# Moving the decoder's weights, the first scores and the loads of x and rows in a four-stage conditioned layer stack

## The chip, the cores and the metric

One core of one Trainium2 chip runs one program. The metric is the device time of that program in microseconds (us). The engines are TensorE (PE in the rows; its weight loads are PEld), VectorE (DVE), ScalarE (ACT), GpSimd (POOL) and SyncE (SP, which here only issues DMAs). Each engine works through its own list of instructions in order; semaphores tie the lists together. SP and ACT each have a hardware DMA queue of their own (q1 and q10 in the profile), and both queues run on the same 16 DMA engines.

## The reference

x is 32 batches of 256 positions by 256 features, f32, with a condition vector of 128 per batch. Four residual layers follow each other, each with weights that the batch's condition scales:

```python
x = x + _L0_cond_ref(x, cond_512, ...)   # down to 64, relu, up to 256; plus its own input
x = x + _L1_cond_ref(x, cond_512, ...)   # modulated 256x256 linear, demodulated, clipped to +-256
x = x + _L2_cond_ref(x, cond_512, ...)   # modulated keys; per position a 16x16 softmax over heads; modulated output
x = x + _L3_cond_ref(x, cond_512, ...)   # weight = (cond @ W_dec + b_dec) @ V, W_dec: 128 x 7710
```

In L2 queries, keys and values are the same matrix kx, and the attention is between the 16 heads of one position: `scores = einsum("bnhd,bnjd->bnhj", kx, kx) / 4`, softmax over j, `out = einsum("bnhj,bnjd->bnhd", A, kx)`. L3 needs the product of the condition and W_dec, 3.9 MB of weights that are read once.

## The kernel before

A batch is 128 partitions by 512 (two halves of 256 features by 256 positions). The 32 batches run as a software pipeline: step i works on several batches at once, so that TensorE always has something. In step i TensorE does, in this order, `down` of batch i+4 (line 354, with `l3_in` of batch i-2), the scores of batch i+1 (line 415), the output projection of batch i-1 (line 447), `attend` of batch i (line 428), `up` of batch i+4 (line 375), the keys of batch i+3 (line 403), a transpose `turn` of batch i (line 437) and `l1` of batch i+4 (line 391). The steps i = -4 to -1 fill the pipeline and have functions of their own, `fill(i, j)`, one on each engine; the order of the calls in `fill` and `step` is the order of that engine's instructions.

What the steps of the prediction touch:

- Decoder. W_dec is loaded into `wds` in two halves. ACT issues the first in the setup (line 514) and the second in `fill(-3)` (line 686). TensorE's `decoder(0)` (line 329) runs in `fill(-2)` and `decoder(1)` at the end of step 0; VectorE's `turn_decoder` (line 921) takes the products out of PSUM.
- Keys of a batch. VectorE adds the bias (`take_keys`, line 955), transposes into `ct` (`turn_keys`, line 963) and into `vt` (`turn_values`, line 970). There is one `ct`. SP issues four DMAs `bk<-ct` (line 250) that lay the keys on diagonals; the scores wait for these, and the next batch's `turn_keys` waits for them too, because they read `ct`. SP then issues `v_dram<-vt` (line 256) and, for the batch before, four DMAs `bv<-v_dram` (line 263).
- Softmax. VectorE's maximum and subtraction (lines 975 and 980), ACT's exponential (line 637), VectorE's sum and reciprocal (985, 990), GpSimd's product (760), VectorE's transpose (995), ACT's masks (630); after `attend`, VectorE's `turn_attended` (1001), which TensorE's `turn` waits for.
- Square roots. ACT's `root(0)` and `root(1)` (line 539) feed the demodulations of L1 and of the output projection. Exponential and square root do not stand in one activation table: a load of a table (`ACT_TABLE_LOAD`) stands wherever ACT goes from one to the other.
- x and rows. A batch's input `xin<-xT` (256 KB) and its row of scales `bc<-rows_dram` (448 KB) are issued by SP for batches 0 to 3 (lines 230 to 242; the rows of 0 and 1 come another way) and by ACT for batches 4 to 31 (lines 544 and 551, in `loads(i + 6, ...)` behind the store of batch i-2, line 555). Their buffers are free when x1 of batch b-2 (line 943), and `wk`, `wd` and `wu` of batch b-2 have been made.

SP's order for b = 1 to 31 is: keys of b, values back of b-1, values out of b.

## Time and profile before

| | |
|---|---|
| runs shown | 381.69, 379.41, 380.76 us; median 380.76 |
| the profiled execution's own time | 381.52 us |
| its span, first to last instruction | 379.7 us (1.82 us lie around it) |
| busy in the span | PE 94%, weight loads 71%, DVE 74%, ACT 75%, POOL 68% |
| mean granted TensorE clock | 0.979 of full speed |
| DMA | 62.6 MB, 165 GB/s; q1 (SP) 24.9% and q10 (ACT) 25.7% of 16 engines |

The profile is one execution. Times in its rows are microseconds from the span's start. A row of the timeline gives start, duration, engine, line, operation, output and inputs, shape, the number of instructions merged, and in brackets the idle time of the engine before it with what ended it. "SPq" and "ACTq" are those engines' sequencers, here their issues of DMAs. The granted clock has two levels, 1.00 (2.4 GHz) and 0.50 (1.2 GHz).

### The profile page before, as it was taken

To read this page: it belongs to the slowest core of one execution; us is meant where nothing else is said; L and a number is where in the kernel's file an instruction comes from. 1 tells how busy PE (TensorE), PEld (TensorE's weight loads), DVE (VectorE), ACT (ScalarE), POOL (GpSimd) and SP (SyncE) were. 2 spreads that over 40 slices of the span, in tenths; PEclk is the share of its full clock that TensorE was granted. 3 is DMA by queue.
4 is the path that set the end of the run, shared out by engine and by line. 5 is a ranking of instruction groups with operands and counts; after the bars stand their busy time and mean duration, and the time that the engine had idled before them with its cause. 6 is when DMAs were issued, how large, how long until landed. Compare 5 with 4: busy or idle time off the path is not lost.

```text
span 379.7 us, 14907 instructions
## 1 busy us (share of the span) xinstructions
PE 356.6 (94%) x5714; PEld 271.1 (71%) x5714; DVE 280.0 (74%) x422; ACT 286.4 (75%) x599; POOL 257.4 (68%) x291
## 2 busy tenths in 40 slices
PE   3999779999999999999999999989999989999875
PEld 3565656777777877767777777777777767787652
DVE  0674879788888778876878888768888876887621
ACT  2735394988888888896888888688889886877852
POOL 6653485877788877775878777777877776742321
PEclk9999678999999999999999999999999999999998
DMA  7649354355455555555556555445555655333311
GB/s 227 249 149 307 124 159 161 99 173 172 160 170 175 181 172 190 190 188 170 166 179 190 182 181 169 138 140 188 190 188 190 183 166 170 105 113 107 121 57 55
DMA packets 44632, 62.60 MB, mean 165 GB/s; under 512 B 6780, under 2 KB 23674, under 8 KB 44314
## 3 DMA queue, kind: packets, MB, share of 16 engines
q10 hardware_dynamic: 13104, 32.85, 25.7%
q1 hardware_dynamic: 31466, 28.86, 24.9%
q8 instruction: 46, 0.75, 0.9%
q14 instruction: 16, 0.13, 0.1%
HBM read 36.41 MB, written 16.89 MB: 140 GB/s over the span
## 4 chain that ended last, share of the span: by engine, by line
PE 83%; issue 4%; DMA 3%; DVE 3%; ACT 2%; ACTq 2%; POOL 1%; SPq 1%; POOLq 0%; DVEq 0%
PE ps_k L403 17%; PE ps_k L447 14%; PE ps L391 13%; PE ps_g L428 8%; PE ps_f L375 8%; PE ps_g L415 8%; PE ps_h L354 7%; PE ps_g L437 4%; DMA bk<-ct 2%; PE ps_g L380 2%; DMA cols<-columns 1%; ACTq L551 1%; PE ps_h L359 1%; PE ps_h L281 1%; POOL wk L774 1%
## 5 line engine op out<-in xcount | busy, mean ns | idle before, releaser
L774 POOL TENSOR_TENSOR wk<-w3s,bc 128x512 f32<-128x512 f32 x28 | 35.6, 1272 | 56.8 <-ACT pa L572 56.8
L403 PE MATMUL ps_k<-wk,x 128*128 128x256 f32 x256 | 67.3, 408 | 3.0 <-POOL x L748 1.9
L447 PE MATMUL ps_k<-su,wo 128*128 128x256 f32 x256 | 64.0, 391 | 1.1 <-ACT wo L609 1.1
L403 PEld LDWEIGHTS ps_k<-wk,x 128*128 128x128 f32 x256 | 48.2, 198 | 19.6 <-issue 13.9
L391 PE MATMUL ps<-x,w 128*128 128x256 f32 x256 | 61.5, 384 | 0.0
L748 POOL TENSOR_TENSOR x<-x,yc 128x512 f32<-128x512 f32 x32 | 41.1, 1284 | 17.8 <-DVE yc L949 17.8
L447 PEld LDWEIGHTS ps_k<-su,wo 128*128 128x128 f32 x256 | 45.9, 189 | 9.3 <-ACT wo L609 1.3
L391 PEld LDWEIGHTS ps<-x,w 128*128 128x128 f32 x256 | 47.4, 194 | 6.0 <-issue 0.5
L415 PE MATMUL ps_g<-bk,km 128*32 128x64 f32 x2048 | 45.0, 222 | 0.9 <-DMA bk<-ct 0.9
L760 POOL TENSOR_TENSOR su<-su,sinv 128x512 f32<-128x512 f32 x32 | 33.6, 1050 | 17.1 <-DVE sinv L990 17.1
L630 ACT ACTIVATE am<-pt,pair 128x512 f32<-128x512 f32 x64 | 42.7, 717 | 0.0
L622 ACT ACTIVATE y<-ps,cols,pa 128x256 f32<-128x256 f32 x64 | 32.7, 561 | 13.0 <-PE ps L391 9.0
L563 ACT ACTIVATE km<-ct,odd 128x512 f32<-128x512 f32 x64 | 42.4, 715 | 0.0
L415 PEld LDWEIGHTS ps_g<-bk,km 128*32 128x32 f32 x2048 | 37.9, 111 | 6.2 <-issue 1.3
L642 ACT COPY su<-ps_g 128x512 f32<-128x512 f32 x32 | 18.7, 586 | 30.0 <-PE ps_g L437 29.9
L767 POOL TENSOR_TENSOR x<-x,su 128x512 f32<-128x512 f32 x32 | 35.0, 1092 | 9.2 <-ACT su L648 9.2
L985 DVE TENSOR_REDUCE ssum<-su 128x32 f32<-128x512 f32 x32 | 21.9, 686 | 24.2 <-ACT su L637 24.2
L380 PE MATMUL ps_g<-rr,vms 34*128 34x256 f32 x128 | 36.9, 404 | 2.9 <-issue 1.5
L428 PEld LDWEIGHTS ps_g<-bv,am 128*32 128x32 f32 x2048 | 30.1, 110 | 12.9 <-issue 12.9
L375 PE MATMUL ps_f<-hid,wu 64*128 64x256 f32 x128 | 37.4, 410 | 1.9 <-issue 1.9
L963 DVE STREAM_TRANSPOSE ct<-kx 128x512 f32<-128x512 f32 x32 | 34.2, 1069 | 6.8 <-DMA bk<-ct 4.8
L428 PE MATMUL ps_g<-bv,am 128*32 128x64 f32 x2048 | 35.2, 220 | 2.4 <-issue 2.4
(111 smaller groups left out, 721.3 us busy)
## 6 DMA issues: line engine op xcount, KB each, us to landing
bc<-rows_dram ACTq DMA_DIRECT2D x28, 448.0 KB, 4.9
bk<-ct SPq DMA_DIRECT2D x128, 64.0 KB
v_dram<-vt SPq DMA_DIRECT2D x32, 256.0 KB, 2.7
bv<-v_dram SPq DMA_DIRECT2D x128, 64.0 KB, 2.5
outT<-su ACTq DMA_DIRECT2D x32, 256.0 KB, 2.1
xin<-xT ACTq DMA_DIRECT2D x28, 256.0 KB, 3.3
su<-wdec ACTq DMA_DIRECT2D x1, 1935.0 KB, 10.5
su<-wdec ACTq DMA_DIRECT2D x1, 1920.0 KB, 8.5
```

Of the source, the lines that this page charges most:

```text
L375: mm = pe.matmul(ps_f[:, c * S:(c + 1) * S], wu[:, c * P:(c + 1) * P], hid[:, :], start=True, stop=True, skip_group_check=True)
L380: mm = pe.matmul(ps_l[:, c * S:(c + 1) * S], vms[LOWP, c * P:(c + 1) * P], rr[LOWP, :], start=True, stop=True, skip_group_check=True)
L391: mm = pe.matmul(ps_1[:, o * S:(o + 1) * S], w1[:, c, o * P:(o + 1) * P], x1[:, c * S:(c + 1) * S], start=(c == 0), stop=(c == C - 1), ski ...
L403: mm = pe.matmul(ps_k[:, a * D:(a + 1) * D], x2[:, slot, c * S + a * P:c * S + (a + 1) * P], wk[:, par, c, :], start=(c == 0), stop=(c == ...
L415: mm = pe.matmul(ps_s[32 * c:32 * c + 32, m * NQ * H:(m + 1) * NQ * H], km[:, 2 * H * g:2 * H * (g + 1)], bk[:, slot, :, H * g:H * g + H], ...
L428: mm = pe.matmul(ps_a[32 * q:32 * q + 32, m * NC * DH:(m + 1) * NC * DH], am[:, 2 * H * g:2 * H * (g + 1)], bv[:, slot, :, DH * v:DH * v + ...
L447: mm = pe.matmul(ps_o[:, o * S:(o + 1) * S], wo[:, par, c, o * P:(o + 1) * P], ot[:, c * S:(c + 1) * S], start=(c == 0), stop=(c == C - 1) ...
L563: ins = act.activation(km[:, :].rearrange("p (u x h) -> p x u h", x=2, h=H)[:, x], ct[:, :].rearrange("p (u h) -> p u h", h=H), ACT.Copy, ...
L630: ins = act.activation(am[:, :].rearrange("p (u x h) -> p x u h", x=2, h=H)[:, x], pt[:, :].rearrange("p (u h) -> p u h", h=H), ACT.Copy, ...
L748: pool.tensor_tensor(x2[:, slot, :], x1[:, :], yc[:, :], ALU.add).then_inc(x2_ready, 1)
L767: pool.tensor_tensor(x3[:, par, :], x2[:, slot, :], zz, ALU.add).then_inc(x3_ready, 1)
L774: pool.tensor_tensor(wk[:, par, :, :], wks[:, :, :], bc[:, par, R_DK:R_DK + D].unsqueeze(1).to_broadcast([P, C, D]), ALU.mult).then_inc(wk ...
```

## The change

ACT loads each half of W_dec with four DMAs instead of one, and the second half already in `fill(-4)`. TensorE does the first scores of the fill before `up`. VectorE's order in the fill changes: the maximum and the subtraction of a softmax stand first, `turn_decoder(0)` stands first in `fill(-2)` instead of last, the variance of the output projection is taken in `fill(-4)` and its demodulation in `fill(-3)` (it stood at the end of step 0); ACT's `root(1)` moves from `fill(-1)` to `fill(-3)`. The loads of x and rows of batches 4 to 31 go from ACT to SP, ahead of the keys of batch b-3.

```diff
@@ SP
-            for b in (2, 3):
+            def load(b, par):
                 after(sp, x1_ready, b - 2)
-                sp.dma_start(xin[:, b - 2, :], xT[b]...).then_inc(x_in[b - 2], 16)
+                sp.dma_start(xin[:, par, :], xT[b]...).then_inc(x_in[par], 16)
+
+                if b >= 4:
+                    after(sp, wk_ready, b - 2)
                 after(sp, wd_ready, b - 2)
                 after(sp, wu_ready, b - 2)
-                sp.dma_start(bc[:, b - 2, :], rows_dram[b:b + 1, :]...).then_inc(bc_in[b - 2], 16)
+                sp.dma_start(bc[:, par, :], rows_dram[b:b + 1, :]...).then_inc(bc_in[par], 16)
+
+            load(2, 0)
+            load(3, 1)
...
             for b in range(1, B):
+                if b + 3 < B:
+                    load(b + 3, (b + 1) % 2)
                 keys_to_diagonal(b, b % 2)
                 values_to_diagonal(b - 1, (b - 1) % 2)
                 values_out(b, b % 2)
@@ TensorE
             def decoder(c):
-                pe.wait_ge(ld_wdec[c], 16)
+                pe.wait_ge(ld_wdec[c], 16 * 4)
...
                 if i == -2:
                     decoder(0)
+                if has(i + 1):
+                    scores(i + 1, (j + 1) % 2)
                 up_and_l3_out(i + 4, i - 2)
-                if has(i + 1):
-                    scores(i + 1, (j + 1) % 2)
@@ ScalarE
+            def load_decoder(c):
+                ends = [c * P * K + n * 32 * K for n in range(4)] + [P * K if c == 0 else (D + 1) * K]
+                for at, end in zip(ends, ends[1:]):
+                    act.dma_start(wds[:, at:end], wdec[:, at:end]).then_inc(ld_wdec[c], 16)
...
-            act.dma_start(wds[:, 0:P * K], wdec[:, 0:P * K]).then_inc(ld_wdec[0], 16)
+            load_decoder(0)
...
-            (load_x, load_bc and loads are gone)
...
             def fill(i, j):
...
                 make_w1(i + 4)
+                if i == -3:
+                    root(1, SU_VARO)
                 if i == -4:
+                    load_decoder(1)
                     root(0, SU_VAR1)
...
-                if i == -3:
-                    act.dma_start(wds[:, P * K:], wdec[:, P * K:]).then_inc(ld_wdec[1], 16)
                 if i == -1:
-                    root(1, SU_VARO)
                     mask_probs(0)
-                if i >= -2:
-                    loads(i + 6, j % 2)
... (and in step)
-                loads(i + 6, j % 2)
@@ VectorE
             def fill(i, j):
+                if i == -2:
+                    turn_decoder(0)
+                if has(i + 1):
+                    softmax_max(i + 1)
+                    softmax_shift(i + 1)
                 make_x1(i + 4, j % 2)
                 if i == -4:
                     first_demodulation()
                 if has(i + 1):
-                    softmax_max(i + 1)
-                    softmax_shift(i + 1)
-                    output_variances()
-                make_wk(i + 4, j % 2)
-                if has(i + 1):
                     softmax_sum(i + 1)
                     softmax_inverse(i + 1)
+                make_wk(i + 4, j % 2)
+                if has(i + 1):
+                    turn_probs(i + 1)
                 if has(i + 3):
                     take_keys(i + 3)
+                if i == -1:
+                    clip(i + 4)
+                if has(i + 3):
                     turn_keys(i + 3, (j + 1) % 2)
-                clip(i + 4)
+                if i == -3:
+                    output_demodulation()
+                if i < -1:
+                    clip(i + 4)
                 if i == -4:
                     rows_of_pairs()
-                if has(i + 1):
-                    turn_probs(i + 1)
+                    output_variances()
                 if has(i + 3):
                     turn_values(i + 3, (j + 1) % 2)
-                if i == -2:
-                    turn_decoder(0)
... (and in step)
-                if isinstance(i, int) and i == 0:
-                    output_demodulation()
```

## Rows read from the trace of the kernel before

**Rows 1.** Stretches: us, busy and count of each engine, granted clock, DMA share, GB/s
```profile
100.00:330.00 230.00, 226.13 (x3947) 176.71 (x3949) 184.02 (x270) 192.35 (x404) 176.09 (x202) 1.00 0.54 173
...
36.20:39.40 3.20, 1.44 (x29) 1.04 (x33) 0.35 (x1) 2.80 (x6) 0.00 (x0) 1.00 0.74 273
39.40:46.20 6.80, 5.73 (x65) 4.64 (x54) 6.73 (x11) 1.26 (x4) 3.54 (x5) 0.50 0.41 118
49.60:53.00 3.40, 1.37 (x66) 1.28 (x67) 2.46 (x4) 3.37 (x9) 3.40 (x3) 1.00 0.75 226
53.00:59.90 6.90, 6.90 (x19) 5.16 (x18) 4.92 (x8) 4.74 (x9) 5.20 (x7) 0.51 0.40 111
```
**Rows 2.** Timeline of the fill: first keys, the second half's load and what waits
```profile
28.03 0.35 ACTq L686 DMA_DIRECT2D su<-wdec  x1
...
39.05 1.06 DVE L963 STREAM_TRANSPOSE ct<-kx 128x512 f32<-128x512 f32 x1 [4.84 <-DMA bk<-ct]
39.06 1.69 PE L415 MATMUL ps_g<-bk,km 128*32 128x64 f32 x64 [0.91 <-DMA bk<-ct]
39.96 0.41 DVE L949 TENSOR_SCALAR yc<-y 128x512 f32<-128x512 f32 x1
41.22 1.88 DVE L921 STREAM_TRANSPOSE pb_all<-ps_g 128x960 f32<-128x960 f32 x1
41.82 3.75 PE L403 MATMUL ps_k<-wk,x 128*128 128x256 f32 x8 [1.07 <-issue]
```
**Rows 3.** DMA issues: output and input, queue, count, KB each, median us to landing
```profile
bc<-rows_dram ACTq DMA_DIRECT2D x28, 448.0 KB, 4.9
...
su<-wdec ACTq DMA_DIRECT2D x1, 1935.0 KB, 10.5
```
**Rows 4.** Timeline from the end of the fill to the decoder's second half
```profile
45.37 2.31 PE L391 MATMUL ps<-x,w 128*128 128x256 f32 x8
48.77 0.43 DVE L949 TENSOR_SCALAR yc<-y 128x512 f32<-128x512 f32 x1 [0.15 <-ACT y L622]
52.71 1.28 ACT L637 ACT_TABLE_LOAD   x1
54.67 0.69 DVE L985 TENSOR_REDUCE ssum<-su 128x32 f32<-128x512 f32 x1 [2.58 <-ACT su L637]
55.66 1.00 DVE L1001 STREAM_TRANSPOSE su<-ps_g 128x512 f32<-128x512 f32 x1
60.71 0.52 DVE L864 RECIPROCAL su<-su 128x64 f32<-128x64 f32 x1
61.13 1.82 PE L329 MATMUL ps_g<-su,cond 128*32 128x480 f32 x16
62.35 0.43 DVE L949 TENSOR_SCALAR yc<-y 128x512 f32<-128x512 f32 x1
```
**Rows 5.** Waits in 100 to 330 us: engine, waited for, us in total, times, longest
```profile
PE ps_k L403 <- POOL x L748: 1.9, 2, 1.1
```
**Rows 6.** One line's issues on ACT: count, ns min/median/max, first and last start
```profile
L551 ACTq DMA_DIRECT2D bc<-rows_dram x28: 339/368/1990, 35.7 to 318.3; - x28
```
**Rows 7.** Timeline of the setup: ACT before its first square root; the third layer
```profile
17.52 0.26 ACT L539 ACTIVATE su<-su 128x64 f32<-128x64 f32 x1 [1.02 <-DVE su L879]
...
33.31 1.89 PE L391 MATMUL ps<-x,w 128*128 128x256 f32 x8
```
**Rows 8.** Timeline of a steady step: keys to keys, x1, SP's issues of keys
```profile
200.61 1.99 PE L403 MATMUL ps_k<-wk,x 128*128 128x256 f32 x8
200.94 0.66 DVE L943 SCALAR_TENSOR_TENSOR x<-xin,ps_f 128x512 f32<-128x512 f32 x1
204.81 2.39 SPq L250 DMA_DIRECT2D bk<-ct  x4
210.61 1.99 PE L403 MATMUL ps_k<-wk,x 128*128 128x256 f32 x8
```
**Rows 9.** A stretch near the end: columns as in rows 1
```profile
373.90:377.00 3.10, 1.85 (x8) 0.80 (x6) 0.94 (x2) 0.47 (x1) 0.00 (x0) 1.00 0.22 85
```

31 lines of the change are left out of this document (8 added, 23 removed).

## The prediction

> **What bounds the kernel now.** I read the granted clock and the busy time by stretches first, then the timeline of the first 62 us, then the waits of the steady part. From 100 to 330 us TensorE is busy 226.13 of 230 us at full clock [rows 1], and a steady step takes 10.00 us (keys of two batches, 200.61 and 210.61) [rows 8]. So the steady part is TensorE's; only its 3.9 idle us can be won there. The fill is another matter. Between 36.2 and 53 us TensorE has idle time, and after it the clock stands at 0.50 (1.2 GHz) twice: in 39.4 to 46.2 and in 53.0 to 59.9 [rows 1]. Ahead of each fall TensorE had been idle for 1.76 of 3.2 us and 2.03 of 3.4 us [rows 1].
>
> What opens the first hole is a DMA. The keys of batch 0 are issued at 27.98, beside the decoder's second half (1935 KB, issued at 28.03, 10.5 us to its landing) [rows 2, 3]. They have landed only at 39.0: VectorE's next key transpose has waited 4.84 us for them, and the first scores start at 39.06 [rows 2]. That one transpose holds the clip behind it (39.96), the clip holds x2, x2 holds the keys of batch 2 at 41.82 [rows 2]. What opens the second hole is the softmax of batch 1: VectorE waits 2.58 us for the exponential, which stands behind a table load of 1.28 us that only the square root of the output projection made necessary [rows 4].
>
> **The decoder's weights.** The second half is issued some 11 us earlier, in four DMAs behind w1 of batch 0. There ACT is idle 1.02 us ahead of its square root at 17.52 [rows 7], and w1 itself took 0.9. Four issues cost 1.5 us at 0.368 each [rows 6], so root(0) comes 0 to 0.5 us late; I take 0.2, and it is on the path, as VectorE's demodulation and the first y hang on it. The transfer ends at 17.2 + 10.5 = 27.7 at the latest [rows 3], just ahead of the first keys. On its way it meets x and rows of batches 2 and 3 on SP's queue. These get later, by at most the few us of the shared engines; they are needed by `wd` of batch 2, which has about 3 us of slack before `down(2)`. The four issues of the first half lie in a wait of ACT for TensorE: nothing.
>
> Then the first keys are issued by 30.4 and land, even with the 4.9 us of the much larger rows transfer [rows 3], at 35.3. `down(3)` ends at about 36.5, so the scores start there and not at 39.06, ahead of `up(3)`, in the time in which ReLU is made; that move costs nothing as long as the keys have come. If they come later, `up(3)`, key(2) and l1(3) are queued behind them.
>
> **VectorE's moved work.** `turn_decoder(0)` (1.88 us [rows 2]) and the output demodulation (1.6 us, 60.71 to 62.35 [rows 4]) come ahead of x1 of batch 2. One us of it falls into a wait for y(1); x1(2) comes 1.4 us later. TensorE's l1(2), which started at 33.31 [rows 7], had most of that as slack: it starts at 33.75, 0.45 late. After that the gains count.
>
> **The chain to clip(3).** y(2) ends at 36.7 (33.75 + 1.9 + 1.05), and clip(2) starts there instead of at 39.96 [rows 2]: 3.2 us. With no hole, keys and l1 of the next layers run at full clock: 1.99 instead of 3.75 us [rows 2, 8] and 1.89 instead of 2.31 [rows 4, 7], 2.2 us. clip(3) stands behind one more VectorE piece: -0.4. Together 5.0 us: clip(3) starts at 43.8 instead of 48.77 [rows 4].
>
> **The chain to decoder(1).** Without the table load the exponential of batch 1 follows its subtraction at once. The gain lies between the load alone, 1.28, and the whole wait, 2.58 [rows 4]; 1.9, because the sum needs an exponential of 0.63 in any case. The order of two transposes changes against that by 0.4. `turn_attended(0)`, which ended at 56.66 [rows 4], ends at 50.2. From there to `decoder(1)` TensorE took 4.47 us (56.66 to 61.13 [rows 4]), with its keys, `turn` and l1 at 1.2 GHz [rows 1]. At full clock `turn` (0.6) and l1 (1.89 [rows 7]) with two hand-overs take 2.7. decoder(1) starts at 52.9 instead of 61.13: 8.2 us. What I cannot see is whether GpSimd's products or the rows of batch 4 come late in this denser schedule; 0 to 0.8 us, I take the middle, so **7.8 us**. The work behind (step 1: softmax of batch 2, x2 of batch 4) comes about 1 us later against TensorE than before; most of it is slack, and I count 0.3 us (0 to 0.7) for l1(5).
>
> **x and rows on SP.** In a steady step x1 is made by 201.60 and the keys' issue starts at 204.81 [rows 8]. SP is idle between, so x and rows are issued some 2.5 us earlier than on ACT and delay nothing; SP's added waits are over before `ct` is made, and the values queued behind have their slack. ACT's gain shows in two places: of its 28 issues of rows most took 0.368 us, the longest 1.99 [rows 6]. Behind these long ones y, the clip and x2 were late, and TensorE's keys waited for x2 twice, 1.9 us in all [rows 5]. With one issue per step left on ACT instead of three I count the whole **1.9 us** (0 to 1.9: such a long issue can hit the store as well). The other stalls of TensorE are waits for nothing that the profile shows and stay.
>
> Two sentences of the Trainium skill bear on this. "ScalarE: Activation LUTs", What ACT_TABLE_LOAD costs, puts a switch of tables at about 2.66 us, a load plus a drain; the row shows 1.28 us and the exponential 0.02 us behind it, so here the measurement decides, and with the page's price the sum would come out 1.4 us lower.
>
> **The sum.** 381.52 (the profiled execution, 0.76 above the median) - 7.8 - 1.9 + 0.3 + 0.2 = **372.3 us**. It is set against that execution, and I don't correct for the 0.76. With every bound at its good end it is 370.6 or so, hence the low end.
>
> **Rivals.**
>
> *The clock falls again.* In the new schedule TensorE still waits for `turn_attended(0)`: key(3) ends at about 48.7 to 49.3, turn starts at 50.2, 1 to 1.6 us idle, and it waits some 0.8 us for the masks ahead of `attend(0)`. Idle time of 1.76 and 2.03 us was followed by a fall [rows 1]; 1.25 of 3.1 us near the end was not [rows 9]. A stretch at 1.2 GHz of 6.9 us [rows 1] takes up to 3.4 us more: **375.7 us**. Chance 0.27.
>
> *VectorE carries the fill.* If the 3.5 us of moved work come through whole, and not 0.45 of them, 3 us of the gain are gone, the holes are wider and the clock falls as well: 372.3 + 3.0 + 2.4 = **377.7 us**. For it: VectorE was busy 6.73 of 6.8 us in 39.4 to 46.2 [rows 1]. Against it: just before, it stood still for 4.84 us [rows 2]. Chance 0.13.
>
> *It doesn't do what it says.* If the second half, shared with x and rows of batches 2 and 3, lands after 28 us, its tail still runs beside the first keys, which then land anywhere up to 39; at that end the fill keeps its hole, and only the table load and the rows' issues are won: 381.52 - 1.9 - 1.9 = **377.7 us**. Chance 0.06.
>
> *SP becomes the bound (slower).* The place is SP's queue in each steady step: rows and x now stand ahead of the keys. "DMA: Bandwidth & Descriptors", Queues, rings and completion order, says that descriptors of one queue are taken in ring order; by that rule alone the keys land behind the rows, 10 us before anyone needs them, and the sum stays. It is slower if the *issue* of the keys waits until the rows ahead have landed. Then a step of SP is 0.7 (x, rows) + 4.9 (landing [rows 3]) + 2.39 (keys [rows 8]) + as much for the values back and out = 10.4 us, over the 10.00 of TensorE from which it decides: 28 steps x 0.4 = 11 us, **383.5 us**. Against it: rows were issued right behind x on one queue 28 times, at a median of 0.368 us [rows 6], with no wait for x's landing. Chance 0.05.
>
> **How the numbers follow.** Forecast 0.46, clock 0.27, VectorE 0.13, no effect of the early load 0.06, SP 0.05, and 0.03 for a slowdown that I don't see. Over 0.5% (1.9 us, about what a measurement of this kernel tells from no change) faster than 380.76 is below 378.9: all of the first two and two thirds of the next two, 0.85. Same: the rest of those, 0.07. Slower: 0.08. The range 370.5 to 378.0 holds most of the forecast, the clock's case and about half of the two at 377.7: 0.79.
>
> **What would show it.** Right: the second half lands before 28 us; the first scores start near 36.5 with no wait for `bk<-ct`; the clip of batch 3 near 44; one table load for the exponential at 38 and none after; decoder(1) near 53; no more waits of TensorE's keys for x2 in the steady part; steps of 10.00 us. Wrong: a stretch at 0.50 after 45 us (the clock), x1(2) later than 33.7 with TensorE idle behind it (VectorE), a wait for `bk<-ct` that stays (the load), steps longer than 10.0 us with SP busy throughout (SP).

## The result and the profile after

The changed kernel takes **369.09 us** (median; 367.94 to 372.34), the kernel before 381.23 us (379.41 to 382.53) beside it: a ratio of 0.970, interval 0.962 to 0.977. The profiled execution took 369.69 us with a span of 367.9 and a mean clock of 0.992. Against the profiled execution of before that is 11.8 us less, where I had counted 9.2. The time lies 3.2 us below the forecast and 1.4 below the low end of its range. It went faster as forecast, but by more than any of my cases allowed. Each ratio in this document is to executions of the kernel before that ran beside the kernel in question (their medians lie between 379.89 and 382.18 us), without those that took over 1.5% more than the fastest.

The timeline of the changed kernel, columns as in [rows 2]; line numbers are those of the changed kernel (L522 loads the decoder's weights, L554 is the square root, L781 makes `wd`, L257 issues the keys, L424 are the scores, L640 is the exponential with its table load, L941 the clip, L437 `attend`, L993 `turn_attended`, L446 `turn`, L338 the decoder, L412 the keys of the next batch):

```profile
15.08 0.88 ACTq L522 DMA_DIRECT2D su<-wdec  x2
15.99 0.97 ACTq L522 DMA_DIRECT2D su<-wdec  x2
17.27 0.26 ACT L554 ACTIVATE su<-su 128x64 f32<-128x64 f32 x1 [1.29 <-DVE su L871]
25.69 0.46 POOL L781 TENSOR_TENSOR wd<-dpj,bc 128x128 f32<-128x128 f32 x1 [2.23 <-DMA bc<-rows_dram]
27.72 2.40 SPq L257 DMA_DIRECT2D bk<-ct  x4
35.34 0.30 PE L424 MATMUL ps_g<-bk,km 128*32 128x64 f32 x4
37.40 1.28 ACT L640 ACT_TABLE_LOAD   x1
37.91 1.97 PE L412 MATMUL ps_k<-wk,x 128*128 128x256 f32 x8
43.66 0.41 DVE L941 TENSOR_SCALAR yc<-y 128x512 f32<-128x512 f32 x1
44.63 1.10 PE L437 MATMUL ps_g<-bv,am 128*32 128x64 f32 x64 [1.15 <-issue]
48.91 0.98 DVE L993 STREAM_TRANSPOSE su<-ps_g 128x512 f32<-128x512 f32 x1
49.95 0.66 PE L446 MATMUL ps_g<-idn,su 128*128 128x128 f32 x4 [1.24 <-DVE su L993]
52.42 1.82 PE L338 MATMUL ps_g<-su,cond 128*32 128x480 f32 x16
60.96 1.96 PE L412 MATMUL ps_k<-wk,x 128*128 128x256 f32 x8 [0.97 <-ACT su L651]
```

Read it against the list at the end of the prediction. The decoder's second half has landed by 23.8 us, as the trace's landings show (forecast: before 28). The first scores start at 35.34 with no wait (39.06 in [rows 2], forecast 36.5). The clip of batch 3 starts at 43.66 (48.77 in [rows 4], forecast 43.8). One table load stands at 37.40 and none behind it. `turn_attended(0)` ends at 49.89 (forecast 50.2), decoder(1) starts at 52.42 (61.13 in [rows 4], forecast 52.9). The two idle times that I had feared for the clock are there and small, 1.15 and 1.24 us. One stall is larger than I counted: the keys at 60.96 have waited 0.97 us for ACT. GpSimd waits 2.23 us for the rows of batch 2. Their transfer takes 3.3 us as before, but it is issued at 22.32 instead of 18.61: SP first waits for a write of rows to DRAM (`rows_dram<-su`), 4.7 us instead of 0.7, beside which the decoder's second half now runs (1.2 us in e4, which loads that half later). TensorE has no idle time from it there.

The same by stretches, columns as in [rows 1]:

```profile
100.00:330.00 230.00, 230.00 (x4041) 180.69 (x4042) 188.52 (x277) 195.49 (x411) 176.87 (x202) 1.00 0.56 174
35.20:43.50 8.30, 8.25 (x164) 6.25 (x160) 7.75 (x12) 6.61 (x13) 4.60 (x6) 1.00 0.52 154
43.50:48.70 5.20, 4.07 (x76) 3.07 (x76) 4.43 (x8) 3.64 (x9) 4.55 (x3) 1.00 0.60 176
48.70:60.00 11.30, 10.05 (x179) 6.84 (x178) 9.07 (x13) 6.52 (x16) 9.07 (x11) 1.00 0.51 153
339.00:342.00 3.00, 1.92 (x20) 1.15 (x19) 1.79 (x3) 2.97 (x8) 1.89 (x2) 0.91 0.57 180
341.40:344.90 3.50, 3.50 (x66) 2.77 (x64) 0.69 (x1) 1.72 (x4) 0.00 (x0) 0.51 0.60 204
```

TensorE is busy all of the 230 us in the steady part (226.13 in [rows 1]). The clock stays at 1.00 through the fill; it falls near the end, from 341.4 to 344.9, and once more from 365.3 on, when TensorE is done (before: from 377.3).

The span divides at the `attend`s of TensorE, taken from the starts of its instructions. This is the table on which the rest of the document rests:

```
us                                    before   after   gain   forecast
start to attend(2)                      76.6    68.8    7.8    7.3
26 steps, attend(2) to attend(28)     265.68  260.02    5.66   1.9
attend(28) to the end                  37.41   39.03   -1.6    0
span                                  379.72  367.88   11.84   9.2
```

The forecast of the first line is 7.8 - 0.3 - 0.2. Against this execution of the kernel before it was right to half a microsecond; against two others with the same fill it would have been less so (see the experiments on the fill). The second is three times what I had given it. The third comes with the clock's fall at 341.4, in this execution of the changed kernel.

The rest of this document is about the second line first, and then about which edit brought the first.

### The profile page after: what moved, and what is told of

Same layout as the page of the kernel before. It is cut to its first block, busy times and chain, and to the rows that moved or that the text cites. A ratio compares the mean times of both kernels' runs of the same rounds, so it can differ in the third digit from the quotient of the medians.

```text
span 367.9 us, 14851 instructions
## 1 busy us (share of the span) xinstructions
PE 350.4 (95%) x5714; PEld 267.3 (73%) x5714; DVE 280.5 (76%) x422; ACT 282.8 (77%) x597; POOL 257.0 (70%) x291
## 4 chain that ended last, share of the span: by engine, by line
PE 82%; DVE 5%; issue 4%; DMA 3%; POOL 3%; ACT 2%; SPq 0%; ACTq 0%; DVEq 0%; POOLq 0%
PE ps_k L456 16%; PE ps_k L412 15%; PE ps L400 13%; PE ps_g L437 8%; PE ps_f L384 8%; PE ps_g L424 8%; PE ps_h L363 7%; PE ps_g L446 4%; DMA w3s<-w3T 2%; DMA bc<-rows_dram 1%; PE ps_g L389 1%; PE ps_h L368 1%; DVE vt L962 1%; DVE su L993 1%; POOL pb_all L746 1%
## 5 line engine op out<-in xcount | busy, mean ns | idle before, releaser
L412 PE MATMUL ps_k<-wk,x 128*128 128x256 f32 x256 | 63.7, 392 | 1.0 <-ACT su L651 1.0
L400 PE MATMUL ps<-x,w 128*128 128x256 f32 x256 | 60.7, 380 | 0.0
L412 PEld LDWEIGHTS ps_k<-wk,x 128*128 128x128 f32 x256 | 46.0, 189 | 16.7 <-issue 11.7
L400 PEld LDWEIGHTS ps<-x,w 128*128 128x128 f32 x256 | 46.3, 190 | 6.1 <-issue 0.8
L424 PE MATMUL ps_g<-bk,km 128*32 128x64 f32 x2048 | 45.7, 223 | 0.0
L424 PEld LDWEIGHTS ps_g<-bk,km 128*32 128x32 f32 x2048 | 38.5, 110 | 5.3 <-issue 0.4
L437 PEld LDWEIGHTS ps_g<-bv,am 128*32 128x32 f32 x2048 | 30.1, 110 | 12.4 <-issue 12.4
L389 PE MATMUL ps_g<-rr,vms 34*128 34x256 f32 x128 | 36.1, 402 | 1.4 <-ACT rr L660 1.4
L651 ACT ACTIVATE su<-ps_k,cols,pb 128x256 f32<-128x256 f32 x64 | 32.7, 562 | 5.7 <-PE ps_k L456 5.0
L437 PE MATMUL ps_g<-bv,am 128*32 128x64 f32 x2048 | 35.2, 220 | 1.8 <-issue 1.8
L384 PE MATMUL ps_f<-hid,wu 64*128 64x256 f32 x128 | 36.0, 401 | 0.6 <-issue 0.5
```

What stands on the lines that cost most here:

```text
L384: mm = pe.matmul(ps_f[:, c * S:(c + 1) * S], wu[:, c * P:(c + 1) * P], hid[:, :], start=True, stop=True, skip_group_check=True)
L389: mm = pe.matmul(ps_l[:, c * S:(c + 1) * S], vms[LOWP, c * P:(c + 1) * P], rr[LOWP, :], start=True, stop=True, skip_group_check=True)
L400: mm = pe.matmul(ps_1[:, o * S:(o + 1) * S], w1[:, c, o * P:(o + 1) * P], x1[:, c * S:(c + 1) * S], start=(c == 0), stop=(c == C - 1), ski ...
L412: mm = pe.matmul(ps_k[:, a * D:(a + 1) * D], x2[:, slot, c * S + a * P:c * S + (a + 1) * P], wk[:, par, c, :], start=(c == 0), stop=(c == ...
L424: mm = pe.matmul(ps_s[32 * c:32 * c + 32, m * NQ * H:(m + 1) * NQ * H], km[:, 2 * H * g:2 * H * (g + 1)], bk[:, slot, :, H * g:H * g + H], ...
L437: mm = pe.matmul(ps_a[32 * q:32 * q + 32, m * NC * DH:(m + 1) * NC * DH], am[:, 2 * H * g:2 * H * (g + 1)], bv[:, slot, :, DH * v:DH * v + ...
```

## Where the steady part lost its time

Two views of the kernel before show more than I used. First, the waits of TensorE from 70 to 338 us, of which I had taken the wait for x2 [rows 5] and left these (line 375 is `up`, 380 is `l3_out`, issued with it):

```profile
PE ps_g L380 <- issue: 1.5, 2, 1.0
PE ps_f L375 <- issue: 0.5, 1, 0.5
```

Second, the timeline around one long issue of rows, which ends in one of the two waits for x2:

```profile
173.65 1.67 ACTq L551 DMA_DIRECT2D bc<-rows_dram  x1
175.44 1.02 ACT L622 ACTIVATE y<-ps,cols,pa 128x256 f32<-128x256 f32 x2 [1.35 <-issue]
176.64 0.20 ACT L572 COPY pa<-pa_all 128x6 f32 x1 [0.17 <-ACT y L622]
176.91 1.28 POOL L774 TENSOR_TENSOR wk<-w3s,bc 128x512 f32<-128x512 f32 x1 [3.97 <-ACT pa L572]
179.27 1.27 POOL L748 TENSOR_TENSOR x<-x,yc 128x512 f32<-128x512 f32 x1
180.64 1.10 PE L403 MATMUL ps_k<-wk,x 128*128 128x256 f32 x4 [0.77 <-POOL x L748]
```

The issue holds ACT until 175.32; y and the copy of the parameters `pa` stand behind it; GpSimd's `wk` waits 3.97 us for that copy; x2 is behind `wk` on GpSimd; the keys wait for x2. That is the chain I had priced at 1.9.

What makes an issue long, and what the stalls inside `up` are, shows in the page's list of DMA queues, here of the changed kernel (the first two are SP's and ACT's queues):

```profile
q1 hardware_dynamic: 39530, 49.05, 43.7%
q10 hardware_dynamic: 5904, 12.67, 9.2%
q8 instruction: 46, 0.75, 0.9%
```

Queue q8 brings in instructions: 46 packets of 16 KB in both kernels. In the trace one starts every 7 us on average in the steady part and takes 0.9 to 1.7 us. I read them as TensorE's instructions, from their number: 5714 matmuls and as many weight loads in 0.75 MB. Of the 31 DMA issues of SP and ACT in 100 to 330 us of the kernel before that take over 0.8 us, 30 coincide with such a packet; of the 237 shorter ones 23 do. So a long issue is one that met a packet. Most packets do TensorE no visible harm. Four do, numbers 7, 17, 27 and 37 (counted from 0), 71 to 73 us apart, in the steps that lose time inside `up`. For these, the table gives when the packet ends, counted from the first score of its step, and by how much that step is longer than 10.00 us. It is worked out from the packets and the starts of TensorE's instructions, over the kernel before, the changed kernel and three experiments that follow:

```
kernel        packet ends (us behind the first score)   step longer by (us)
after          1.84   2.30   2.58   2.64                 0     0     0     0
e3             3.19   3.34   3.49   3.53                 0     0     0.19  0.40
e2             3.57   3.68   4.19   4.50                 0.27  0.17  0.91  1.43
e15            2.78   4.20   3.72   3.74                 0     0.80  0.46  0.68
before         3.51   4.28   4.27   4.63                 0.28  0.77  0.94  1.73
```

In this table, by and large, the later the packet, the longer the step; none of these packets that ended by 3.34 us cost anything, and all that ended from 3.49 us on did. TensorE's stalls inside `up` of 0.50, 0.47 and 1.04 us stand in the last three steps of the last line. The rest of the excess shows as no idle time: in the first of these steps, two matmuls of `up` start 0.17 and 0.28 us late, and no view lists it.

So the steady part has two losses: late packets (steps of 10.28, 10.77, 10.94 and 11.73 us, 3.7 us in all), and long issues on ACT ahead of y, which hit the step behind (10.81 and 11.14, 1.95 us). They make up the 5.7 us. My bound of 3.9 us from TensorE's idle time was too low, because the views book part of a late packet as busy.

## The experiments on the steady part

**Only the loads, and all but the loads.** e1 is the kernel before with the issues of x and rows moved to SP as in the change. e2 is the changed kernel with these issues back on ACT. The edit of e1, cut (e2 is its reverse on the changed kernel):

```diff
@@ SyncE
             for b in range(1, B):
+                if b + 3 < B:
+                    load(b + 3, (b + 1) % 2)
                 keys_to_diagonal(b, b % 2)
@@ ScalarE, step
-                loads(i + 6, j % 2)
                 if has(i + 4):
                     y(i + 4)
```

> The kernel before, with x and rows of batches 4 to 31 issued by SyncE ahead of the keys of batch b-3, and nothing else of the change. Measured so far: the 26 steps from attend of batch 2 to attend of batch 28 took 265.7 us before and 260.1 us after, so 5.6 us are gone there, and I had counted 1.9. Theory T1 (the rows' transfer lies beside what TensorE needs, so its stalls for nothing that the profile shows come from the loads too): the 26 steps take 260.0 to 260.5 us, the whole kernel is 5 to 6 us faster than before, and the fill is as before (decoder(1) near 61 us). Theory T2 (only the long issues of rows on ScalarE count, as I had it; the rest is chance or belongs to the fill): the 26 steps take 263.5 to 264 us and the gain is 1.5 to 2.5 us.

> The changed kernel with x and rows of batches 4 to 31 back on ScalarE, behind the store, as before; the fill stays changed. T1: the 26 steps take 264 to 266 us again, with TensorE standing still in the middle of up (lines 384 and 389 of the changed kernel) and its keys waiting for x2; the kernel is about 5.5 us slower than the changed one, 374 to 375 us. T2: 263.5 us at most is lost in the steps by long issues alone, the kernel is about 2 us slower than the changed one. If parts of the fill's gain hung on the earlier loads of batches 4 and 5, decoder(1) starts later than the 52.4 us of the changed kernel.

e1 took 374.34 us (373.46 to 379.33; ratio 0.984, 0.969 to 0.999), its 26 steps 259.98. e2 took 374.81 us (373.64 to 377.29; 0.987, 0.974 to 0.999), its 26 steps 265.78. So the move of the loads is worth all of the 5.7 us, alone and undone. In e2 the waits of before are back, of both kinds (L404 are the keys, L381 is `l3_out`, L755 makes x2):

```profile
PE ps_k L404 <- POOL x L755: 2.8, 3, 1.3
PE ps_g L381 <- issue: 1.2, 2, 0.7
```

**SP as issuer, at the old place in the step.** e3 is the changed kernel, with SP waiting for ACT's copy of the turned tile before it issues x:

```diff
             def load(b, par):
                 after(sp, x1_ready, b - 2)
+                if b >= 7:
+                    after(sp, ot_ready, b - 6)
```

> The changed kernel, with x and rows still on SyncE but held until ScalarE has copied the turned tile of step b-6 (the point behind which ScalarE issued them before), so that the transfers run at the old place in the step, some 2.3 us later. ScalarE issues only the store. Two parts of the 5.6 us come apart here: the part that hangs on when the rows' transfer runs comes back, the part that hangs on who issues it does not. If the place in the step is what counts (TensorE's next instructions wait behind the rows' transfer), the stalls inside up come back, three of them some 72 us apart, and the 26 steps take 263 to 264 us, 3 to 4 us more than in the changed kernel. If the issuer is what counts, the steps stay at 10.00 us and the 26 take 260.0 to 260.5.

371.54 us (369.69 to 372.31; 0.979, 0.968 to 0.989), 26 steps 260.58, no wait of TensorE over 0.2 us in them. At the old place on SP, 0.6 of the 5.7 us come back. The long issues are still there, and on SP they hold nobody who is in a hurry (count, ns min/median/max, first and last start):

```profile
L248 SPq DMA_DIRECT2D bc<-rows_dram x30: 319/397/2252, 20.9 to 306.1; - x30
```

**Later still.** e8 holds x and rows back until the keys of the batch are in `ct`:

```diff
             def load(b, par):
                 after(sp, x1_ready, b - 2)
+                if b >= 4:
+                    after(sp, ct_ready, b - 3)
```

> The changed kernel, x and rows still on SyncE and ahead of the keys, but held until the keys of batch b-3 are ready (some 1 us later in the step than in the run that held them until ScalarE's copy, some 3 us later than in the changed kernel). That earlier run kept its steps at 10.00 us, yet the 16 KB instruction packets of TensorE that fall behind the rows began at 2.4 to 2.6 us into the step, against 1.0 to 1.3 in the changed kernel and 3.0 to 3.4 in the kernel before. If these packets wait for the rows' transfer and TensorE stands still as soon as they come too late (place), they begin later than 3 us now, TensorE stands still inside up again, and the 26 steps take 262.5 to 266 us though ScalarE issues no rows. If it matters only that ScalarE issues the rows, on a second queue (issuer), the 26 steps stay at 260.0 to 260.7 us.

380.53 us (377.01 to 383.22; 0.999, 0.995 to 1.004), 26 steps 268.1. The gain is gone, but for another reason than I had written. The 26 steps lose 8.1 us against the changed kernel; another 6.5 lie ahead of them, where the clock fell at 23.1 and 50.4. The packets 17, 27 and 37 were early (they ended 1.6 to 2.3 us behind the first score). What was late is the rows themselves: GpSimd waits for them in 23 of the 26 steps, and TensorE's `down` (L365) stands behind the x that GpSimd makes after that (L761) (waits from 70 to 338 us):

```profile
POOL wd L783 <- DMA bc<-rows_dram: 27.9, 23, 2.0
PE ps_h L365 <- POOL x L761: 5.5, 9, 1.1
```

So e8 does not tell place from issuer. At this point I held the issuer to be the cause, as e3 seemed to say. The next four runs were made to test that, all on the kernel before.

**ACT's issues behind y, and ACT's issues early.** e13 lets y go ahead of them; e14 has them 2.3 us earlier in the step, about where SP issues them in the changed kernel, and leaves ACT as the issuer:

```diff
@@ e13, ScalarE, step
-                loads(i + 6, j % 2)
                 if has(i + 4):
                     y(i + 4)
+                loads(i + 6, j % 2)
@@ e14, ScalarE, step
+                loads(i + 6, j % 2)
                 if has(i):
                     take_turned(i)
...
-                loads(i + 6, j % 2)
                 if has(i + 4):
                     y(i + 4)
```

> The kernel before, with ACT's two issues of x and rows behind y of the same step instead of ahead of it. The 26 steps from attend(2) to attend(28) took 265.68 us before. Chain on ACT: a long issue (up to 1.99 us) no longer stands ahead of y, the clip and x2; TensorE's two waits of the keys for x2 (0.77 and 1.10) go, the stalls inside up (0.50, 0.47, 1.04) stay: 26 steps in 263 to 264 us, total near 378.5. Place alone: issues 1 us later, packets of instructions no earlier, both kinds stay: 265 to 266 us. Issue on ACT ahead of y is everything: both kinds go, 260 to 261 us, total near 375.5.

> The kernel before, with ACT's issues of x and rows in the idle time ahead of its copy of the turned tile, some 2 us earlier in the step, where SP issues them in the changed kernel. Place decides: TensorE's instruction packets 17, 27 and 37 end near 2.3 us behind the first score of their step instead of 4.3 to 4.6, no stalls inside up, no waits for x2: 26 steps in 260 to 261 us, total near 375.5. ACT as issuer decides: the packets come as late as before, stalls and waits stay: 264 to 266 us, total near 380. Between them (long issues of ACT now hold the copy of the turned tile and the output chain instead): 261 to 264.

e13: 377.88 us (376.9 to 380.12; 0.992, 0.986 to 0.998), 26 steps 262.79. The sum fell in none of my three bands, and the kinds went the other way round from what I expected: the stalls inside `up` are gone (packets end at 1.8 to 2.6), and the waits for x2 stay, since the copy of `pa` that GpSimd's `wk` needs now stands behind the issues:

```profile
PE ps_k L403 <- POOL x L748: 1.9, 4, 1.1
L551 ACTq DMA_DIRECT2D bc<-rows_dram x28: 334/367/1395, 34.9 to 314.7; - x28
```

e14: 375.46 us (374.21 to 377.18; 0.985, 0.979 to 0.992), 26 steps **259.99**. All of the gain of the steady part is there with ACT as issuer. TensorE has no wait in 100 to 330 us, packets end at 2.2 to 2.5, and no issue of rows is longer than 0.496 us:

```profile
L551 ACTq DMA_DIRECT2D bc<-rows_dram x28: 335/339/496, 35.3 to 310.0; - x28
```

**x alone, rows alone.** e15 moves x to SP and leaves the rows on ACT; e16 moves the rows and leaves x (ACT's own issue of what moved goes, not shown):

```diff
@@ SyncE, e15
             for b in range(1, B):
+                if b + 3 < B:
+                    after(sp, x1_ready, b + 1)
+                    sp.dma_start(xin[:, (b + 1) % 2, :], xT[b + 3]...).then_inc(x_in[(b + 1) % 2], 16)
@@ SyncE, e16
             for b in range(1, B):
+                if b + 3 < B:
+                    after(sp, wk_ready, b + 1)
+                    after(sp, wd_ready, b + 1)
+                    after(sp, wu_ready, b + 1)
+                    sp.dma_start(bc[:, (b + 1) % 2, :], rows_dram[b + 3:b + 4, :]...).then_inc(bc_in[(b + 1) % 2], 16)
```

> The kernel before, with x of batches 4 to 31 issued by SP ahead of the keys, rows still by ACT at the old place. The rows (448 KB, the issue of up to 1.99 us) are the cause: 26 steps in 264.5 to 266 us, stalls inside up and waits for x2 stay, total near 380. The number of ACT's issues is the cause: a third of the 5.66 us goes, about 264. x is the cause: 260 to 261.

> The kernel before, with the rows of batches 4 to 31 issued by SP ahead of the keys, x still by ACT at the old place. The rows are the cause: 26 steps in 260 to 261 us, no stalls inside up, no waits for x2, total near 375. The number of ACT's issues is the cause: half to two thirds of the 5.66 us goes, about 262. x is the cause: 265 to 266.

e15: 377.7 us (377.4 to 378.95; 0.991, 0.985 to 0.997), 26 steps 261.92. e16: 376.07 us (373.25 to 378.79; 0.986, 0.979 to 0.994), 26 steps 259.98. With the rows out of the old place nothing is left of the loss. With x gone and the rows there, only the late packets are left (their three steps hold all of the 1.9 us); the rows' issue, now half a microsecond earlier, met no packet (0.513 us at most).

**What follows.** When the rows are issued, as the median time before the first score of the step (from the starts of the issues, 90 to 330 us), and what the 26 steps took:

```
kernel   rows issued by, when          x by   packets 17, 27, 37 end     longest issue of rows   26 steps
before   ACT, 0.72 us ahead            ACT    4.28  4.27  4.63           1.99                    265.68
e2       ACT, 0.72 ahead               ACT    3.68  4.19  4.50           2.18                    265.78
e15      ACT, 1.23 ahead               SP     4.20  3.72  3.74           0.51                    261.92
e3       SP, 0.98 ahead                SP     3.34  3.49  3.53           2.25                    260.58
e14      ACT, 3.02 ahead               ACT    2.38  2.49  2.24           0.40                    259.99
e16      SP, 4.41 ahead                ACT    2.14  2.61  2.19           1.52                    259.98
e1       SP, 3.29 ahead                SP     2.90  1.87  1.93           0.39                    259.98
after    SP, 3.29 ahead                SP     2.30  2.58  2.64           0.40                    260.02
e13      ACT, 0.36 behind              ACT    2.57  2.04  1.83           1.40                    262.79
```

Two causes add up. Where the rows start 0.7 to 1.2 us ahead of the first score, the packet that is due about 1 us behind it comes 1 to 2 us late; 3 us earlier or 0.4 later it does not. And where ACT's issue meets a packet, what stands behind it on ACT is late: y in the kernel before, the copy of `pa` in e13. The change removes both, the first by the place, the second by place and issuer. A cause of both is the old place on ACT: either the other place (e14) or the other engine (e3, but for 0.6 us) takes away nearly all of it. With like places of the rows the packets end later in e15 (ACT) than in e3 (SP), but there x lies elsewhere too (SP issues it 3.75 us ahead in e15, 1.44 in e3); and why a packet starts late beside the rows at all, is not shown. That both go through the same 16 DMA engines would fit, but no run here takes the rows' packets apart from the instructions'. That the packets carry TensorE's instructions is read from their number, not shown.

## The experiments on the fill

Each of these is the changed kernel with one part undone.

```diff
@@ e4: second half of W_dec back in fill(-3), still four DMAs
                 if i == -4:
-                    load_decoder(1)
                     root(0, SU_VAR1)
...
                 if i == -3:
                     mask_keys(0)
+                    load_decoder(1)
@@ e5: each half one DMA, early place
-                ends = [c * P * K + n * 32 * K for n in range(4)] + [P * K if c == 0 else (D + 1) * K]
+                ends = [c * P * K, P * K if c == 0 else (D + 1) * K]
@@ e6: root(1) back in fill(-1), output_demodulation() back in step 0
@@ e10: turn_decoder(0) last in fill(-2)
@@ e11: scores behind up_and_l3_out again
```

e9 is e4 and e5 together: one DMA for each half, the second at its old place.

> The changed kernel with the decoder's second half, still in four DMAs, back in fill(-3), behind the mask of the keys of batch 0. My theory (its transfer beside the first keys is what opened the first hole): the first keys land 2 to 5 us later than in the changed kernel, the first scores start at 37 to 40 us instead of 35.3 and wait for the keys, VectorE's key transpose of batch 1 waits again; decoder(1) starts 2 to 4 us later than 52.4, the kernel is 2 to 6 us slower than the changed one, the upper end with a stretch of TensorE at 1.2 GHz. The rival (the four smaller transfers alone free the keys, wherever they are issued): the first scores start within 0.7 us of 35.3 and the time is the same within 1 us.

> The changed kernel with each half of the decoder's weights in one DMA instead of four, at the places of the change. If the place of the second half is what counts: first scores within 0.7 us of 35.3, the same time within 1 us; x and rows of batch 2, which ran beside the four transfers, land later than at 25.7 and their scaling by GpSimd starts up to 2 us later, still ahead of TensorE's need. If the size of the pieces counts: rows of batch 2 later than 27 us, down of batch 2 waits, and 1 to 3 us are lost.

> The changed kernel with the second square root back in fill(-1) and the output demodulation back at the end of step 0 (the variance stays in fill(-4)). Two table loads of 1.28 us come back between the exponentials of batches 0 and 1. My sum had 1.9 us (1.28 to 2.58) for the wait that they caused, less the 1.6 us of VectorE work that leaves the front: turn_attended(0) starts 1 to 2 us later than 48.9, decoder(1) 1 to 2 us later than 52.4, and the longer idle time of TensorE ahead of turn(0) (1.24 us in the changed kernel, then 2.2 to 3.2) is followed by a stretch at 1.2 GHz: 4 to 6 us slower than the changed kernel. Rival (the loads fall into idle time of ScalarE): within 1 us of the changed kernel and no stretch at 1.2 GHz before 330 us.

> The changed kernel with both edits of the decoder's weights undone: one DMA for each half, and the second half in fill(-3). Each edit undone alone moved the first scores by only 0.8 to 0.9 us (36.2 and 36.3 against 35.3). If either edit alone frees the first keys, undoing both brings the hole back: keys landing near 39 as before, the first scores at 38 to 39.5 with TensorE waiting for the keys, decoder(1) 3 to 4 us later than 52.4, and a stretch at 1.2 GHz, 4 to 7 us slower than the changed kernel. If the keys were freed by something else (the rows of batch 4 leaving ScalarE's queue), the first scores start by 36.5 and the kernel is within 1.5 us of the changed one.

> The changed kernel with turn_decoder(0) last in fill(-2) instead of first. I counted its 1.88 us at the front as a loss of 0.45 us for l1 of batch 2. If that is right, x1 of batch 2 comes 1.4 to 1.9 us earlier, l1 of batch 2 starts 0.2 to 0.5 us earlier, and the 1.88 us now stand ahead of the first softmax: turn_attended(0) later by 0 to 1 us, the kernel 0 to 1 us slower than the changed one. If VectorE has room there, no difference.

> The changed kernel with the first scores behind up of batch 3, as before. I counted nothing for the move, with the keys there in time. In the changed kernel the scores run while ScalarE makes the ReLU that up waits for, so putting them behind makes TensorE idle for about 0.9 us (36.2 to 37.0 in the kernel before) and starts the first softmax about 2 us later: turn_attended(0) 0.5 to 2 us later, the kernel 0.5 to 2 us slower, up to 4 with a stretch at 1.2 GHz. If the softmax has slack there, within 0.4 us.

Measured, with the starts read from the traces; attend(2) is the end of the fill in the table above, and the last column is the fall of the clock to 0.50 ahead of 100 us:

```
kernel                    us, median (range)         ratio (interval)       first scores  decoder(1)  attend(2)  clock at 0.50
after                     369.09 (367.94 to 372.34)  0.970 (0.962, 0.977)   35.34         52.42       68.84      none
e4 second half late       369.82 (369.16 to 370.29)  0.970 (0.962, 0.977)   36.29         53.72       70.11      none
e5 one DMA                370.76 (369.90 to 372.93)  0.974 (0.965, 0.982)   36.20         53.38       69.79      none
e9 both                   369.91 (368.81 to 370.54)  0.974 (0.968, 0.980)   36.90         53.66       70.06      none
e6 root(1) late           373.52 (373.04 to 375.33)  0.981 (0.973, 0.989)   35.97         55.70       72.19      47.6 to 54.4
e10 turn_decoder last     371.06 (370.78 to 371.23)  0.977 (0.971, 0.983)   35.25         53.54       69.96      none
e11 scores behind up      369.55 (368.86 to 373.35)  0.976 (0.968, 0.984)   37.56         53.33       69.70      none
e2 loads on ACT           374.81 (373.64 to 377.29)  0.987 (0.974, 0.999)   36.28         54.37       70.75      46.7 to 50.1
```

**The decoder's load held the keys, and that cost little.** VectorE's key transpose of batch 1 waits for the keys of batch 0. Here it is in the changed kernel, in e4, and in e1, which loads the decoder as the kernel before does:

```profile
34.60 1.05 DVE L955 STREAM_TRANSPOSE ct<-kx 128x512 f32<-128x512 f32 x1
36.28 1.07 DVE L955 STREAM_TRANSPOSE ct<-kx 128x512 f32<-128x512 f32 x1 [1.44 <-DMA bk<-ct]
37.28 1.06 DVE L948 STREAM_TRANSPOSE ct<-kx 128x512 f32<-128x512 f32 x1 [2.80 <-DMA bk<-ct]
```

In all eight kernels that issue the second half beside the first keys (before, e1, e4, e9, e13 to e16) this transpose waits 1.4 to 4.8 us. It starts 0.3 to 0.5 us behind the landing of that half (in e4, of the third of its four pieces). In all ten that issue the half earlier (e5 with one DMA among them) it does not wait at all. So this part of the mechanism was right: the place of the load decides when the keys land, and the number of its DMAs does not free them. What I had wrong is the price. I expected 2 us and more from undoing the place (e4), and 4 to 7 from undoing both edits (e9). In e9 TensorE waits for the keys again, but the scores start at 36.90 and not at 39.06:

```profile
36.87 0.97 PEld L424 LDWEIGHTS ps_g<-bk,km 128*32 128x32 f32 x64 [1.46 <-issue]
36.89 1.07 DVE L955 STREAM_TRANSPOSE ct<-kx 128x512 f32<-128x512 f32 x1 [2.35 <-DMA bk<-ct]
36.90 1.10 PE L424 MATMUL ps_g<-bk,km 128*32 128x64 f32 x64 [1.01 <-DMA bk<-ct]
```

Without a wait for the keys the scores start at 35.3 to 36.7 in the changed kernel and seven of its variants, so most of the keys' delay falls into time in which they are not needed. attend(2) comes 1.2 us later in e9 and 1.3 in e4, and the whole kernel is 0.8 and 0.7 us slower, within its spread.

The kernel before that I had read was a slow case of its own order. Its load took 10.5 us to land; in the six other kernels that issue the second half late as one DMA it took 8.0 to 9.2. e13 and e14 leave the fill as it was in the kernel before. They start their first scores at 36.87 and 37.24, have one fall of the clock ahead of 100 us instead of two, and reach decoder(1), at the end of step 0, which has their edit, at 57.33 and 58.54. attend(2) comes at 74.90 and 76.40, against 76.63 in the execution that I read. So the gain of the fill is 6.1 to 7.8 us, depending on the execution it is set against. The medians say much the same: e1, e14 and e16 have the steady part's whole gain at 374.34, 375.46 and 376.07, and from there to 369.09 are 5.3 to 7.0 us.

**The largest single part is the square root.** With root(1) and the output demodulation at their old places (e6) two table loads stand in the way again, and `attend(0)` waits 2.07 us. The clock falls behind it, which the stretches show (columns as in [rows 1]; the first is the stretch before the fall):

```profile
43.32 1.28 ACT L554 ACT_TABLE_LOAD   x1
47.28 1.28 ACT L640 ACT_TABLE_LOAD   x1
44.00:47.60 3.60, 1.53 (x74) 1.31 (x67) 3.57 (x6) 3.57 (x9) 2.70 (x2) 1.00 0.62 212
47.60:54.40 6.80, 6.80 (x19) 5.06 (x18) 4.62 (x8) 4.65 (x9) 6.19 (x8) 0.50 0.57 173
```

TensorE is busy 1.53 of 3.60 us and then runs at 1.2 GHz for 6.8 us, which takes 3.4 us more than at 2.4 GHz. attend(2) comes 3.35 us later than in the changed kernel: the fall, and 0.9 us more of waiting ahead of `attend(0)`, less the 1.24 us that `turn` no longer waits, make 3.1 of them. The medians differ by 4.4 us. The run does not take the table loads apart from the demodulation that moved with them. The other parts undone cost 0.5 to 2.0 us each by the medians, e2's part of the fill (decoder(1) 2.0 us later) among them. Differences under some 2 us between two of these runs I do not separate, as the fill of one and the same kernel moves by as much.

**The two moved orders.** With `turn_decoder(0)` last (e10), l1 of batch 2 starts at 32.96 instead of 33.05; I had counted 0.45 us for this, and it is 0.1. The loss stands behind it: decoder(1) comes 1.1 us later. With the scores behind `up` (e11), for which I had counted nothing, the scores start 2.2 us and decoder(1) 0.9 us later. In e5, where I expected the rows of batch 2 to land later, GpSimd starts on them at 26.88 instead of 25.69, and TensorE does not wait for it.

**Step 1.** The 0.97 us ahead of the keys at 60.96 do not stand in the kernel before as I read it; e1, e13 and e14, with its order in the fill, have the same wait there (1.0 to 1.4 us). ACT's list has the exponential of batch 2 ahead of the output projection's result `z(0)`, which the keys' PSUM tile waits for. e7 turns the two around in step 1:

```diff
@@ ScalarE, step
-                if has(i + 1):
-                    exp(i + 1)
                 if isinstance(i, int) and i == 1:
                     first_demodulation()
+                    z(0, 0)
+                if has(i + 1):
+                    exp(i + 1)
-                if has(i - 1) and not (isinstance(i, int) and i == B):
+                if has(i - 1) and not (isinstance(i, int) and i in (1, B)):
                     z(i - 1, (j + 1) % 2)
```

> The changed kernel with z of batch 0 ahead of the exponential of batch 2 on ScalarE in step 1. In the changed kernel TensorE's keys of batch 4 stood still for 0.97 us at 60.0, waiting for this z, which stood behind the exponential. If that wait ends last there, step 1 takes 10.0 to 10.1 us instead of 11.0 and the kernel is about 1 us faster than the changed one. If the clip and x2 of batch 4 (ready at 58.9) or VectorE's turn end last, the gain is under 0.4 us.

367.56 us (367.48 to 368.7; 0.965, 0.957 to 0.973). Step 1 takes 10.2 us in place of 11.0, and the keys come without a wait (L651 is z, L640 the exponential):

```profile
58.36 1.02 ACT L651 ACTIVATE su<-ps_k,cols,pb 128x256 f32<-128x256 f32 x2 [1.61 <-PE ps_k L456]
59.40 0.63 ACT L640 ACTIVATE su<-su 128x512 f32<-128x512 f32 x1
60.28 1.99 PE L412 MATMUL ps_k<-wk,x 128*128 128x256 f32 x8
```

e12 adds to e7 another order on VectorE in `fill(-1)`: the keys and the transpose of the softmax ahead of `make_wk(3)`, and `turn_values(2)` in step 0.

```diff
@@ VectorE, fill
-                make_wk(i + 4, j % 2)
-                if has(i + 1):
-                    turn_probs(i + 1)
+                if i < -1:
+                    make_wk(i + 4, j % 2)
                 if has(i + 3):
                     take_keys(i + 3)
                 if i == -1:
+                    turn_probs(0)
+                    make_wk(i + 4, j % 2)
                     clip(i + 4)
...
-                if has(i + 3):
+                if has(i + 3) and i < -1:
                     turn_values(i + 3, (j + 1) % 2)
@@ VectorE, step
+                if isinstance(i, int) and i == 0:
+                    turn_values(2, 0)
```

> The run with z of batch 0 ahead of the exponential of batch 2 (367.56 us), with two more orders on VectorE: in fill(-1) the keys' bias and the turned probabilities of batch 0 ahead of wk of batch 3, and the values' transpose of batch 2 in step 0, in the time in which VectorE waits for the exponential of batch 1. TensorE stood still for 1.33 us ahead of attend(0) and 1.26 us ahead of turn(0). If VectorE's order ends last there, each of the two gets 0.5 to 0.8 us shorter, decoder(1) starts 0.6 to 1.3 us earlier, 366.3 to 367.0 us. If the rows of batch 4, GpSimd's products or x2 of batch 3 end last, the gain is under 0.3 us.

367.01 us (366.49 to 372.55; 0.963, 0.960 to 0.966), the lowest median here, some 2 us below the changed kernel. Of these, 1.5 are e7's by the medians, of which the traces show 0.8 in step 1. The wait ahead of `turn` is 0.65 us instead of 1.26 in e7, as expected, but the one ahead of `attend(0)` is 1.13 instead of 1.33; decoder(1) starts at 52.16 instead of 52.78. By attend(2) nothing is left of it (68.54, in e7 68.39), as step 1 takes 10.6 us. So the gain of e12 over e7 is not shown.

## Why the prediction was right or wrong

**The failed step: "x and rows on SP".** I counted 1.9 us (0 to 1.9), the keys' waits for x2, and wrote: "The other stalls of TensorE are waits for nothing that the profile shows and stay." They went: 5.66 us were won (e1, e2). For the two waits that it named the term was right (the two steps behind long issues lost 1.95 us). What it put at nothing were the steps with late packets, 3.7 us in all, and that alone is more than the miss of the whole. Two things led there. I took "waits for nothing that the profile shows" to mean that no edit could reach them, though the three stalls came some 72 us apart (168.7, 240.2, 312.3), as every tenth instruction packet does; the list of queues has those packets in a line of their own. And I bounded the steady part's possible gain by TensorE's idle time, "only its 3.9 idle us can be won there". The steps' lengths said more: 265.68 us for 26 steps, against 260.0 at the 10.00 that I had read myself [rows 8].

**"Delay nothing".** That SP issues x and rows some 2.5 us earlier and delays nothing held: no step over 10.05 us. That this earlier place alone would bring the whole gain, I did not see: e14 has it all with ACT still issuing.

**The fill.** The sum for it was right to 0.5 us, and its stations to some 1 us, but that was in part luck: it was set against the execution on whose slow keys it had been built, and against those of e13 and e14 the same fill gains 6.1 and 7.6 us. Its reasons were right for the table load and the clock (e6), and for what held the keys. The price of the decoder's weights was wrong. To them I gave the 3.2 us of the clip and through the closed hole most of the 2.2 of the clock; undone, they cost 1.2 us at attend(2). The rival "it doesn't do what it says" priced a hole that stays open at 377.7 us; with the decoder's edits undone the time is 369.91 (e9). One execution of the kernel before, with its keys at 39.0, made that price look certain.

**root(0)** was to be 0.2 us late. It is not: ACT waits for VectorE ahead of it, 1.29 us in the changed kernel and 1.02 before, so the four issues fell into idle time. It starts at 17.27 instead of 17.52, as the whole setup comes 0.3 us earlier in this execution.

**l1(5)**, 0.3 us (0 to 0.7) for the work behind step 0: step 1 took 11.0 us instead of 10.1, so 0.9. The place was nearly right (softmax of batch 2 against TensorE), the instruction wrong: the exponential stands ahead of z(0) (e7). And the 10.1 were a short step 1 for that order; in e1, e13 and e14 it takes 11.1 to 11.4.

**The rivals.** The clock did not fall in the fill: idle times of 1.15 and 1.24 us, about what I had computed (0.8, and 1 to 1.6), came without a fall. The case was a real one. Of the eighteen kernels, nine waited 0.61 to 1.33 us ahead of `attend(0)`, and the clock fell there in none; nine waited 2.07 to 2.96 us, and it fell in all but e16, which waited 2.96. So the wait alone does not decide it. The 0.52 us of idle time near 23 us show that too: e8, e15 and e16 had a fall behind them, and the kernel before, with the same idle time, had none. One reading of mine was wrong here. I had taken the stretch of [rows 9] for idle time without a fall, but the clock stands at 0.50 from 377.3 on, and TensorE had nothing more to do by then, so it says nothing either way:

```profile
377.00:379.70 2.70, 0.00 (x0) 0.00 (x0) 0.21 (x1) 0.00 (x0) 0.00 (x0) 0.56 0.25 97
```

VectorE did not carry the fill: the third l1 started at 33.05 against 33.31 in [rows 7], ahead of the 33.75 that I allowed. SP did not become the bound. The table load of 1.28 us stood as the row had it.

**The end** cost 1.6 us that nobody had moved, with a fall of the clock from 341.4. Why it fell there is not shown: the idle times ahead of it (0.44 and 0.63 us) stand at the same place in the kernel before (0.42 and 0.64), without a fall:

```profile
352.46:355.46 3.00, 1.94 (x32) 1.20 (x34) 1.76 (x3) 2.97 (x8) 1.88 (x2) 1.00 0.64 216
```

e6 and e10 fall at this place too, and e5, e14 and e16 some 15 us later. All five have the longer tail (38.99 to 39.04 us against 37.4); the kernels without such a fall have the shorter one.

## What to carry to other kernels

Measure a steady part by the length of its steps, not by the idle time of its busiest engine; what is lost to late instructions shows partly as busy time. A stall for no visible reason that comes back at a fixed distance is worth setting against the instruction packets in the list of queues, and a long DMA issue too; then move the large transfer in the step, or give its issue to an engine with nothing urgent behind it. And before a price is read from one execution's fill, see whether a second execution of the same order has it: what held the keys was read rightly from one, what it cost was not.

## What the runs showed of the hardware

- DMA issues of 0.8 to 2.0 us, where the medians of the lines are 0.34 to 0.59 us, came with a 16 KB packet of instructions: 30 of the 31 in the steady part of the kernel before, on SP and on ACT alike, against 23 of the 237 shorter ones.
- Where the rows' transfer was issued 0.7 to 1.2 us ahead of a step's first score, the packet due behind it came 1 to 2 us later, and one that ended 3.5 to 4.6 us behind that score lengthened the step by 0.2 to 1.7 us.
- A load of 1.9 MB on ACT's queue beside the first keys on SP's held the keys until 0.3 to 0.5 us after its own landing in seven kernels; in ten that issued it earlier nothing waited for the keys.
- The same idle time of TensorE came with and without a fall of the clock: 0.44 and 0.63 us in the changed kernel with one, 0.42 and 0.64 in the kernel before without.
